# The order of the work beside the edge sums of a graph layer: the dense chain shifted by half a group against the sort

**Profile.** The page is one execution under the profiler, slowest core; times in us unless marked ns, Lnnn a source line. Parts: engine busy times, 40 slices in busy tenths (PEclk is TensorE's granted clock), DMA queues, the critical chain, the costliest instruction groups (busy, mean ns, idle before and its releaser), DMA issues.

```text
span 1540.2 us, 21881 instructions
## 1 busy us (share of the span) xinstructions
PE 1211.7 (79%) x6731; PEld 1039.9 (68%) x6731; DVE 948.4 (62%) x2610; ACT 368.7 (24%) x831; POOL 579.3 (38%) x586
## 2 busy tenths in 40 slices
PE   0579888888796968788787969887339999999990
PEld 0466666667574847566675748667339999999990
DVE  2962377777878787878778787788552222222225
ACT  0445332315051423223150514111111111111110
POOL 1420377635435261716254352610033333333320
PEclk9879979888998979798989889997559999999995
DMA  3211133312122130303121121302058999999967
GB/s 118 68 35 35 57 103 96 89 38 73 52 59 72 39 89 23 101 23 95 35 76 52 59 67 44 89 21 69 16 208 291 333 327 338 333 333 329 338 215 256
DMA packets 118268, 196.13 MB, mean 127 GB/s; under 512 B 13420, under 2 KB 67498, under 8 KB 118186
## 3 DMA queue, kind: packets, MB, share of 16 engines
q1 hardware_dynamic: 92074, 123.82, 24.2%
q0 software_dynamic: 26112, 71.34, 14.8%
HBM read 177.12 MB, written 17.99 MB: 127 GB/s over the span
## 4 chain that ended last, share of the span: by engine, by line
PE 60%; DVE 22%; DVEq 6%; issue 5%; DMA 3%; SPq 2%; POOL 1%; ACT 0%; ACTq 0%; POOLq 0%
PE psum L903 15%; PE psum L913 7%; PE psum L828 6%; PE psum L762 6%; PE psum L837 6%; DVE agg L1108 5%; PE psum L640 5%; PE psum L771 3%; DVE agg L1114 3%; PE psum L671 2%; DVE hot L1096 2%; DVEq L1032 2%; PE psum L680 1%; PE psum L723 1%; PE psum L752 1%
## 5 line engine op out<-in xcount | busy, mean ns | idle before, releaser
L577 POOL DMA_INDIRECT arena<-y_rows,gather_i x416 | 407.3, 979 | 508.1 <-DVEq L1032 300.6
L828 PE MATMUL psum<-arena,hot 128*128 128x256 f32 x832 | 265.7, 456 | 114.6 <-DVE hot L1096 90.0
L828 PEld LDWEIGHTS psum<-arena,hot 128*128 128x128 f32 x832 | 172.5, 223 | 168.2 <-DVE hot L1096 104.5
L1108 DVE TENSOR_TENSOR agg<-psum,agg 128x256 f32 x416 | 175.8, 422 | 38.9 <-PE psum L828 37.6
L903 PEld LDWEIGHTS psum<-arena 128*128 128x128 f32 x1536 | 180.4, 193 | 4.9 <-issue 2.5
L903 PE MATMUL psum<-arena 128*128 128x128 f32 x1536 | 180.9, 276 | 2.0 <-DVE arena L1391 2.0
L1398 DVE TENSOR_TENSOR arena<-psum,arena 128x512 f32<-128x512 f32 x64 | 44.3, 692 | 203.9 <-PE psum L903 203.9
L1114 DVE TENSOR_TENSOR agg<-psum,agg 128x512 f32<-128x512 f32 x156 | 107.2, 687 | 91.5 <-PE psum L837 91.2
L1096 DVE TENSOR_SCALAR hot<-iota_all,node_in_bin,listed 128x128 f32<-128x128 f32 x416 | 141.4, 349 | 29.4 <-issue 28.5
L837 PE MATMUL psum<-arena,hot 128*128 x624 | 153.8, 381 | 0.0
L600 POOL DMA_INDIRECT chosen_rows<-arena,back_at x64 | 63.2, 987 | 219.1 <-DVE arena L1405 214.4
(11 more groups left out here) (208 smaller groups left out, 1631.4 us busy)
## 6 DMA issues: line engine op xcount, KB each, us to landing
arena<-in_L_ffn_w_dram SPq DMA_DIRECT2D x144, 512.0 KB, 5.7
xnT<-in_L_ffn_w_dram SPq DMA_DIRECT2D x48, 512.0 KB
arena<-y_rows,gather_i POOLq DMA_INDIRECT x416, 2.8
arena<-chosen_rows SPq DMA_DIRECT2D x8, 640.0 KB, 8.9
agg<-in_x_dram SPq DMA_DIRECT2D x4, 640.0 KB, 11.0
y_rows<-arena SPq DMA_DIRECT2D x4, 640.0 KB, 3.6
n_rows<-arena SPq DMA_DIRECT2D x4, 640.0 KB
out_dram<-agg SPq DMA_DIRECT2D x4, 640.0 KB
```

The lines of the kernel that those rows point to most:

```text
L577: pool.indirect_dma_start(rows[h][:, t, :], None, y_rows, bass.IndirectOffsetOnAxis(ap=gather_i[h][:, t:t + 1], axis=0)).then_inc(gathered ...
L828: pe.matmul(bank_of(g, t // 2)[:, (t % 2) * C:(t % 2 + 1) * C], hot[:, n % HOTS, :], rows[h][:, t, :], start=True, stop=True).then_inc(met, 1)
L1108: dve.tensor_tensor(own, bank_of(g, t // 2)[:, (t % 2) * C:(t % 2 + 1) * C], own, ALU.add).then_inc(evicted, 1)
```

**Old kernel.**

| | kernel before |
|---|---|
| median of three runs | 1541.83 us |
| profiled execution, its own time | 1541.99 us |
| its span | 1540.2 us |
| mean granted TensorE clock | 0.885 of full speed |
| TensorE matmul busy | 1211.7 us (79%) |
| VectorE busy | 948.4 us (62%) |
| ScalarE busy | 368.7 us (24%) |
| GpSimd busy | 579.3 us (38%) |
| chain that ended last | PE 60%, DVE 22%, DVEq 6%, issue 5%, DMA 3% |

**Task.**

```python
xn = layernorm(x)
x = x + segment_sum(edge_weight[:, None] * xn[src], dst) @ gnn_W.T + b   # sparse part
      + mix(xn)                                                          # dense part, below
x = x + moe(layernorm(x))                                                # 16 experts, top 2

def mix(x):                       # linear attention, then an MLP
    Q = elu(x @ Wq) + 1           # "query"
    msg = (Q @ KV) / (Q @ K.sum)  # "attend", "message"
    msg = layernorm(msg @ Wm) * g1 + b1               # "merge", "first_norm"
    h = relu(concatenate([x, msg]) @ W1) @ W2         # "hidden", "down"
    return x + layernorm(h) * g2 + b2                 # "residual"
```

**Modification.** The pieces beside the steps get other step numbers. The attention product and the message of group g+1, and the transposes of that message, are placed at steps 50 to 55 of group g (before: steps 4, 6 and 11 of group g+1); for group 0 they stand before the loop. Merge, statistics and first norm go from steps 15 to 21 to steps 1 to 4; the four W1 products from steps 27 to 35 to steps 15 to 24; the query product from 39 to 41; the four reorders from 31, 37, 44 and 51 to 33, 47, 52 and 53. On VectorE the sort is cut into single operations at their own steps: marks, scan and the four parts of the places at steps 11 to 22, and each record as one mark and three single fields at steps 23 to 51. The bin numbers of group g+1 are loaded after crossing step 4 (step 36) in place of the end of the group. TensorE signals `rows_named` once it has its row numbers, and GpSimd waits for it before the next gather into the same half. ScalarE's order follows the new order. The computation is the same.

```diff
@@ -462,26 +462,26 @@
             act.wait_ge(weights_loaded, 16 * 11)
             for g in range(NG):
                 sorts = g + 2 < NG
-                if g + 1 < NG:
-                    keep_list(g + 1)
+                more = g + 1 < NG
                 message_turned(g)
                 std(0, g)
+                if more:
+                    keep_list(g + 1)
+                n1_turned(g)
                 if sorts:
                     slot_hot(g + 2, 0)
-                n1_turned(g)
-                if sorts:
                     slot_hot(g + 2, 1)
                 hidden_relu(g, 0)
+                hidden_relu(g, 1)
                 if sorts:
                     slot_hot(g + 2, 2)
-                hidden_relu(g, 1)
-                if sorts:
-                    slot_hot(g + 2, 3)
-                if g + 1 < NG:
+                if more:
                     act.preload_act_table(ACT.Exp)
                     query_exp(g + 1)
                     act.preload_act_table(ACT.Sqrt)
                 std(1, g)
+                if sorts:
+                    slot_hot(g + 2, 3)
 
             def turned(t):
                 act.wait_ge(n3_turned, t + 1)
@@ -573,6 +573,7 @@
                 pool.wait_ge(list_ready, g + 1)
                 if g >= 2:
                     pool.wait_ge(met, (g - 1) * STEPS)
+                    pool.wait_ge(rows_named, g)
                 for t in range(GT):
                     pool.indirect_dma_start(rows[h][:, t, :], None, y_rows,
                                             bass.IndirectOffsetOnAxis(ap=gather_i[h][:, t:t + 1], axis=0)).then_inc(gathered[h][t // GC], 16)
@@ -729,6 +730,8 @@
                 pe.wait_ge(d_elu, i + 1)
                 if i == 0:
                     pe.wait_ge(kvd_ready, 1)
+                else:
+                    pe.wait_ge(d_relu, 2 * i)
                 for j in range(len(pair_of(i))):
                     for m in range(KC):
                         last = pe.matmul(bank[5 + j][:, m * (P + HPC):(m + 1) * (P + HPC)], q_elu[:, m * w + j * P:m * w + (j + 1) * P],
@@ -775,42 +778,41 @@
 
             def beside(g, step):
                 sorts, more = g + 2 < NG, g + 1 < NG
-                if step == 4:
-                    attend(g)
-                if step == 5 and more:
+                if step == 1:
+                    merge(g)
+                if step == 3 and more:
                     turn_list(g + 1)
-                if step == 8 and more:
+                if step == 11:
+                    turn_tok(g, d_n1, d_n1T)
+                if step == 14 and more:
                     pick_list(g + 1)
-                if step == 11:
-                    turn_tok(g, d_msg, d_msgT)
-                if step == 13 and sorts:
-                    prefix(g + 2)
                 if step == 15:
-                    merge(g)
+                    hidden(g, 0)
+                if step == 18:
+                    if sorts:
+                        prefix(g + 2)
+                if step == 20:
+                    hidden(g, 1)
+                if step == 22:
+                    hidden(g, 2)
                 if step == 24:
-                    turn_tok(g, d_n1, d_n1T)
-                if step == 27:
-                    hidden(g, 0)
-                if step == 29:
-                    hidden(g, 1)
-                if step == 31 and sorts:
+                    hidden(g, 3)
+                if step == 33 and sorts:
                     reorder(g + 2, 0)
-                if step == 33:
-                    hidden(g, 2)
-                if step == 35:
-                    hidden(g, 3)
-                if step == 37 and sorts:
+                if step == 41 and more:
+                    query(g + 1)
+                if step == 43:
+                    down(g, 0)
+                if step == 45 and len(pair_of(g)) == 2:
+                    down(g, 1)
+                if step == 47 and sorts:
                     reorder(g + 2, 1)
-                if step == 39 and more:
-                    query(g + 1)
-                if step == 42:
-                    down(g, 0)
-                if step == 44 and sorts:
-                    reorder(g + 2, 2)
-                if step == 46 and len(pair_of(g)) == 2:
-                    down(g, 1)
-                if step == 51 and sorts:
-                    reorder(g + 2, 3)
+                if step == 50 and more:
+                    attend(g + 1)
+                if step in (52, 53) and sorts:
+                    reorder(g + 2, step - 50)
+                if step == 55 and more:
+                    turn_tok(g + 1, d_msg, d_msgT)
 
             def add_up(g):
                 h = g % 2
@@ -818,6 +820,7 @@
                 _, row_of = nc.values_load_multi_w_load_instructions(
                     cross_row[h][0:1, :], engines=PE, min_val=0, max_val=GT - 1,
                     skip_runtime_bounds_check_because="tiles are clipped when the list is made")
+                pe.sem_inc(rows_named, 1)
                 for t in range(GT):
                     n = g * STEPS + t
                     if t % GC == 0:
@@ -841,6 +844,8 @@
 
             pe.wait_ge(weights_loaded, 16 * 11)
             query(0)
+            attend(0)
+            turn_tok(0, d_msg, d_msgT)
             for g in range(NG):
                 add_up(g)
 
@@ -963,45 +968,68 @@
                 last.then_inc(xn_ready, 1)
 
 
-            def count_bins(g):
-
+            def mark_bins(g):
                 dve.tensor_tensor(in_bin[:, :, :], edges_of(bin_f, g).unsqueeze(1).to_broadcast([P, BINS, GE]),
                                   iota[:, 0:BINS].unsqueeze(2).to_broadcast([P, BINS, GE]), ALU.is_equal)
-                dve.drain()
+
+            def count_marks(g):
                 flat = in_bin[:, :, :].rearrange("p b c -> p (b c)")
+                dve.drain()
                 dve.tensor_tensor_scan(count[:, 1:1 + BINS * GE], flat, flat, 0.0, ALU.add, ALU.max).then_inc(counts_ready, 1)
 
-            def find_places(g):
+            places = count[:, 1:1 + BINS * GE].rearrange("p (b c) -> p b c", c=GE)
+
+            def add_prefix(g):
                 dve.wait_ge(prefix_ready, g + 1)
-                places = count[:, 1:1 + BINS * GE].rearrange("p (b c) -> p b c", c=GE)
                 dve.scalar_tensor_tensor(places, cross_before.unsqueeze(2).to_broadcast([P, BINS, GE]), -1.0, places,
                                          ALU.add, ALU.add)
                 dve.tensor_copy(ends[:, :], ends_col)
+
+            def mask_places(g):
                 dve.drain()
                 dve.tensor_tensor(places, places, in_bin[:, :, :], ALU.mult)
-
                 dve.tensor_scalar(meets[:, :], tile_start[:, :], ends[:, 0:1], None, ALU.is_ge)
+
+            def sum_places(g):
                 dve.drain()
                 with nc.allow_low_precision(reason="each sum is one whole number and zeros"):
                     dve.tensor_reduce(place_i[:, 0, :], places.rearrange("p b c -> p c b"), AX, ALU.add)
+
+            def split_places(g):
                 dve.drain()
                 dve.tensor_scalar(place_i[:, 1, :], place_i[:, 0, :], 7, None, ALU.arith_shift_right)
                 dve.tensor_scalar(place_i[:, 2, :], place_i[:, 0, :], P - 1, None, ALU.bitwise_and)
                 dve.drain()
                 dve.tensor_scalar(place_f[:, :], place_i[:, 2, :], -1.0, None, ALU.mult).then_inc(places_ready, 1)
 
-            def make_records(g, k):
+            def count_bins(g):
+                mark_bins(g)
+                count_marks(g)
+
+            def find_places(g):
+                for part in (add_prefix, mask_places, sum_places, split_places):
+                    part(g)
+
+            def mark_tiles(g, k):
                 own = slice(k * CH, (k + 1) * CH)
                 dve.drain()
                 dve.tensor_tensor(in_tile[:, :, :], place_i[:, 1, own].unsqueeze(2).to_broadcast([P, CH, GT]),
                                   iota[:, 0:GT].unsqueeze(1).to_broadcast([P, CH, GT]), ALU.is_equal)
-                dve.drain()
-                if g * CHUNKS + k >= 2:
-                    dve.wait_ge(reordered, g * CHUNKS + k - 1)
+
+            def make_field(g, k, f):
+                if f == 0:
+                    dve.drain()
+                    if g * CHUNKS + k >= 2:
+                        dve.wait_ge(reordered, g * CHUNKS + k - 1)
+                last = dve.tensor_tensor(record[k % 2][:, :, f, :], in_tile[:, :, :],
+                                         edges_of(edge[:, f, :], g, k).unsqueeze(2).to_broadcast([P, CH, GT]), ALU.mult)
+                if f == FIELDS - 1:
+                    last.then_inc(record_ready, 1)
+
+            def make_records(g, k):
+                mark_tiles(g, k)
                 for f in range(FIELDS):
-                    last = dve.tensor_tensor(record[k % 2][:, :, f, :], in_tile[:, :, :],
-                                             edges_of(edge[:, f, :], g, k).unsqueeze(2).to_broadcast([P, CH, GT]), ALU.mult)
```

(79 more changed lines are left out.)

**Effect.** New time over old: 0.9414, so faster.

The kernel after takes 1447.54 us, the median of 8 runs (1445.38 to 1453.67), against 1538.53 us for the kernel before, timed beside it: a ratio of 0.9414, with a 95% interval of 0.9396 to 0.9431. One of eight executions of the kernel before was a slow one, of 1941.13 us, and does not enter the ratio. The profiled execution took 1448.32 us, with a span of 1446.6 us.

The account below looks back on a forecast made before the run. VectorE was taken to bound each group's tile steps, TensorE its crossing steps. A group falls from 71.5 to 63.5 us; less 2.5 for hand-offs, 5.5 in each of 11 groups saves 60 us: 1482 us, range 1450 to 1522.

Parts of the forecast that it names:

- Two engines taking turns: Within a group: VectorE bounds the tile steps (busy 33.57 of 38.3 us), TensorE the crossing steps (27.72 of 28.9).
- The give-back for hand-offs: Around the end of the group: 2.5 of the 8 us gained are lost to engine hand-offs that now stand closer together.
- The groups at the ends: Over the whole run: 5.5 us counted alike in each of 11 groups with a sort, 60 us in all.
- Where it would come from: Within a group: tile steps fall 5.3 us to 33, crossing steps are left at 28.5, the end falls from 4.3 to 2.0.
- The way to the other side: Across the end of the group: attention product, message, transposes and merge stall 3 us at each of three hand-offs, about 1555 us.
- the balance of the two engines: Within a group: message and most of a record leave VectorE's half; second-half W1 products move to the first, where TensorE has room.

**Why the prediction was wrong in size and right in kind.**

The main cause: VectorE has 57 to 58 us of its own work in a group whatever the order, and a group takes that plus the time that VectorE stands still. The change took the standing from 13.0 to 5.4 us a group, of the 8.1 us by which the mean group fell (70.7 to 62.6). Of these 7.6 us, 5.6 are waits for matmuls of the crossing steps (7.7 to 2.1) and 2.0 the gap of the register load (2.26 to 0.24). That a group is VectorE's work plus its waits is bookkeeping; what the runs add is that in eleven orders of the same work the group less VectorE's waits lay between 57.1 and 57.9 us.

**Two engines taking turns: right.** The prediction said that VectorE bounds the tile steps and TensorE the crossing steps, and that both would give something back. In one middle group the tile steps went from 38.3 to 35.5 us, the crossing steps from 28.9 to 25.7, the list and register load at the end from 4.3 to 2.6.

**The give-back for hand-offs: the step that failed.** The prediction added up three parts, 33 us of tile steps, 28.5 of crossing steps and 2.0 for the end, to 63.5 us for a group of 71.5, and the same cut measured 63.8. From the 8 us of gain it then took 2.5 for hand-offs between engines across the end of the group. The dense chain's hand-offs there cost next to nothing: over the ten middle groups TensorE was idle for 0.0 us before the transposes of message and norm and before the merge. Its long waits are those of the sort, 3.0 us before the prefix and 2.1 us for the last record, and they are inside the measured 63.8. Without this term the sum gives 8 us in each of 11 groups, 88 us, about 1454 us, inside the stated range. The forecast of 5.5 us in a group against the measured 8.1 makes 26 us over ten groups, of the 34 by which 60 us fell short of the spans' difference of 94.

**The groups at the ends: left out.** The prediction counted one equal gain in each of 11 groups. Ten groups gave 81 us; the start and the first group gave 5, and the last two groups, which sort nothing, another 8. This is 13 where the count allowed 5.5.

**Where it would come from: wrong, and the good sum was luck.** The prediction gave 5.3 us to the tile steps, 0.4 to the crossing steps and 2.3 to the end. They gave 2.8, 3.2 and 1.7; the errors cancel to 0.3 us. In the tile steps VectorE's work did fall as forecast, from 33.57 to 30.49 us (31.5 was forecast), but the time that it was not busy there was put at 1.5 us and measured 5.0, since the wait for tile matmuls did not fall: 2.9 us a group before, 3.0 after. In the crossing steps the prediction left TensorE its work, because a reorder, the attention product and transposes come for the W1 products that go. In the window TensorE's work fell from 27.72 to 23.66 us and VectorE's rose from 20.55 to 22.84, so VectorE had work where it had waited. By line, as means of the ten middle groups, the W1 products took 3.78 us out of TensorE's window, and the reorders, the attention product and the transposes brought in 2.35. Another 2.35 us were tile steps of the next group: before the change TensorE did five of them early, within this window, and then stood for 3.44 us in the group shown; after it, they come later.

**The way to the other side: did not come.** Three stalls of 3 us each around the end of the group were named as the risk, with 1555 us. TensorE is busy for 2.60 of the 2.60 us of the list there.

**The parts.** The prediction's reason was the balance of the two engines, and the gain belongs to no one move. In the kernel before, the register load moved alone gives 1.4% (1519.6 us), the chain shifted alone 1.7% (1511.9 us), the new steps of the sort alone 2.6% (1501.0 us). That adds up to 5.7%; the three together, with the W1 products still late, give 7.5%. With chain and load in their new places, four kernels tell the rest:

| with chain and load as after | W1 products at old steps | W1 products in the first half |
|---|---|---|
| sort at old steps | 1473.96 us, 0.9558 | 1441.43 us, 0.9357 |
| sort at new steps | 1425.27 us, 0.9253 | 1447.54 us, 0.9414 (the change) |

In percent of the time of the kernel before, the later sort gives 3.1% and the earlier W1 products give 2.0%. Both together give 1.4%: the second one costs 1.6% or 0.6%. Both relieve the same stretch. VectorE's wait for crossing matmuls is 2.0 us a group with both at old steps, nothing with either one moved, and 2.1 us with both. With both, TensorE reaches the last reorder 2.1 us before its record is made; with the W1 products late it waits there for 0.03 us a group. And a W1 product stands behind a 3.05 us stall in the tile steps, where each four of its eight matmuls take 1.91 us in place of 1.03. Part of the later sort's 3.1% is another thing: the gap of the register load is 1.1 us a group with the sort at old steps and 0.3 us with it at the new ones, by an estimate 10 us over 12 groups.

That the W1 products cost time where they were put is the opposite of what the prediction said of them. The single record fields, also a part of the change, cost 1.8% against whole pieces (1423.3 us); half of that is the last field at step 51 (1435.1 us with it at 49), and the other half stays open. The load, the chain's shift and either of the two others are the gain; the change does more than it needs.

In the kernel with the sort at its new steps, the late W1 products stand at 35 and 37, not at 33 and 35 as in the kernel before. The four kernels of the table compare with kernels before that were timed beside them, at 1538 to 1542 us, so their ratios are the better numbers. The old-sort pair moves the reorders, the prefix, the list's products and the order of ScalarE together with VectorE's sort; which of these counts was not tried one by one. Nor were the new steps of the query, the down products, the second statistics and the residual, which all four kernels share.

**What to carry to other kernels.**

When two engines walk through the same steps with a bounded lead, find the one whose own work plus its waits makes up the time, add up its waits by what ended them, and count a move only by the wait that it removes. Two moves that relieve the same stretch are substitutes: try each with and without the other. Here the second brought TensorE to the last reorder before its record was made (a wait of 21.2 us over ten groups, against 0.3). A record or product that another engine consumes at a step should be done some steps ahead of it; two steps were too few here, with a wait of 2.1 us a group, and with four steps 0.9 us were left.

**What the runs showed of the hardware.**

A register load of VectorE's sequencer can be hidden. It takes 2.10 us for 32 bin numbers in either kernel. Behind the list, which ends with a drain (put there by the kernel so that VectorE's earlier operations are done), the next operation of VectorE waits all of it; the kernel before, VectorE's timeline:

```profile
399.38 0.47 DVE L1028 TENSOR_SCALAR met_first<-start_i,tile_no 32x24 f32<-32x24 int32 x2
402.10 0.35 DVE L1096 TENSOR_SCALAR hot<-iota_all,node_in_bin,listed 128x128 f32<-128x128 f32 x1 [2.26 <-issue]
```

In the kernel after the load begins at 353.2 us, says the view of its line:

```profile
L1060 DVEq TENSOR_LOAD <-bin_of x1: 2100/2100/2100, 353.2 to 353.2; - x1
```

and VectorE works on, with operations that stand ahead of it in the program, and loses 0.22 us:

```profile
353.30 0.34 DVE L1129 TENSOR_SCALAR hot<-iota_all,picked 128x128 f32<-128x128 f32 x1
353.55 0.68 DVE L1142 TENSOR_TENSOR agg<-psum,agg 128x512 f32<-128x512 f32 x1
354.15 0.41 DVE L1024 TENSOR_TENSOR record<-in_tile,edge 128x256 f32<-128x256 f32 x1
354.49 0.36 DVE L1129 TENSOR_SCALAR hot<-iota_all,picked 128x128 f32<-128x128 f32 x1
354.74 0.42 DVE L1024 TENSOR_TENSOR record<-in_tile,edge 128x256 f32<-128x256 f32 x1
355.38 0.35 DVE L1129 TENSOR_SCALAR hot<-iota_all,picked 128x128 f32<-128x128 f32 x1 [0.22 <-issue]
```

The Trainium skill, Advanced Engine Details and Errata, section Sequencer and Instruction Queues, has the sequencer push engine instructions into a queue and go on, and gives VectorE's queue a depth of 8 on trn2. The trace agrees as far as it goes: five operations, 2.21 us of work, were still to run when the load began; no run here shows the depth. How much is hidden depends on what is queued. With the load alone moved to the same step in the kernel before, a whole record stands there with a drain ahead of its fields; the load began at 367.2 us, with 1.09 us of record fields beside it, and left a gap of 1.15 us:

```profile
367.09 1.09 DVE L1002 TENSOR_TENSOR record<-in_tile,edge 128x256 f32<-128x256 f32 x3
369.34 0.35 DVE L1101 TENSOR_SCALAR hot<-iota_all,picked 128x128 f32<-128x128 f32 x1 [1.15 <-issue]
```

So the load began right behind a drain where one stood before it (behind the list at 399.9 us), and with five operations outstanding where none stood near. No run took a drain away by itself, so that the drain sets its start is not shown.

TensorE's granted clock over the tile steps was 0.80 in the kernel before (mean of ten groups) and 0.93 after, that is, less time at the lower of its levels of 1.2 and 2.4 GHz; over the crossing steps it was 1.00 before and 0.91 after. With the chain shifted, the load moved, and the W1 products and the sort both at old steps it was 0.81 in the tile steps again, and yet the kernel was 4.4% faster than before: the clock does not set the time by itself here.
